# A new front stage: six patch buffers, S4 on VectorE alone, text normalised on ScalarE, Toeplitz blocks for both halves from one product

## The edit

SyncE keeps six patch buffers, and GpSimd six gathers in flight instead of three. The s10 product is made on VectorE. VectorE takes all patch statistics ahead of the text loop; in the loop it merges, takes statistics and normalises patch triples; ScalarE normalises the text tiles, from a scale and a bias that GpSimd makes in four small operations. The Toeplitz product is 128 columns wide and gives both halves, with a mask applied as the scale of the copy; the DMA copy is gone. The loops of this stage are unrolled.

```diff
+NXP, NGA = 6, 6
-            for s in range(2):
-                sp.dma_start(xP_sb[s], xP[s * P:(s + 1) * P, :]).then_inc(patch_loaded[s], 16)
...
+            for j in range(PT):
+                if j >= NXP:
+                    sp.wait_ge(S["patch_done"], j - NXP + 1)
+                sp.dma_start(xP_sb[j % NXP], xP[j * P:(j + 1) * P, :]).then_inc(patch_loaded[j % NXP], 16)
...
-            for n in range(4):
-                o = OT + quarter * n
-                sp.dma_start(A[64:128, o:o + quarter], A[0:64, o:o + quarter]).then_inc(toep_copied[n], 16)
...
 # GpSimd
-            g.add(tt(p4[0], over_m(v10r), ca_r, ALU.mult))
...
-            g(tt(p4[2], p4[2], p4[3], ALU.subtract))
+            def inv_std(q):
+                tt = nc.gpsimd.tensor_tensor
+                c = slice(3 * q, 3 * q + 3)
+                mean, var = [mv2[:, 6 * q:6 * q + 6].rearrange("p (s r) -> p s r", r=2)[:, :, r] for r in range(2)]
+                g = Link(pool, S["inv_step"], 3 * q)
+                pool.wait_ge(S["var_ready"], q + 1)
+                g(tt(veps[:, c], var, eps3[:, :], ALU.add))
+                g(tt(std2[:, c], veps[:, c], expo[:, :], ALU.pow))
+                g(tt(veps[:, c], mean, std2[:, c], ALU.mult))
+                tt(nmr[:, c], veps[:, c], neg3[:, :], ALU.mult).then_inc(S["rstd_ready"], 1)
+
+            def masked(k):
+                if k >= 2:
+                    pool.wait_ge(S["eT_psum"], k - 1)
+                for n in range(3 * k, 3 * k + 3):
+                    pool.wait_ge(gathered[n % NGA], 16 * (n // NGA) + 16)
...
+            for k in range(4):
+                masked(k)
+            for q in range(PT // 3):
+                inv_std(q)
+            for k in range(TRIPLES):
+                inv_std(PT // 3 + k)
+                if k + 4 < TRIPLES:
+                    masked(k + 4)
 # ScalarE
-                nc.scalar.activation(Tz[0:64, :, 2 * n:2 * n + 2], PS[0:64, 512 * (6 + n % 2):512 * (7 + n % 2)]
-                                     .rearrange("p (t h) -> p h t", t=2), ACT.Copy).then_inc(S["toep_ready"], 1)
+                for u in range(2):
+                    tt = 2 * n + u
+                    last = nc.scalar.activation(Tz[:, :, tt], bank(6 + n % 2, D, D * u), ACT.Copy, scale=keep_sb[:, tt:tt + 1])
+                last.then_inc(S["toep_ready"], 1)
...
+            def norm(q):
+                act.wait_ge(S["rstd_ready"], q + 1)
+                for j in range(3 * q, 3 * q + 3):
+                    nc.scalar.activation(x_tile(j), h_tile(j), ACT.Identity, bias=nmr[:, j:j + 1], scale=std2[:, j:j + 1])\
+                        .then_inc(S["xn_ready"], 1)
             for k in range(TRIPLES):
-                if 0 < k < TRIPLES - 1:
-                    text_copy(k + 1)
+                if k + 2 < TRIPLES:
+                    text_copy(k + 2)
                 for n in toeplitz_share(k):
                     toeplitz_copy(n)
+                if k >= 2:
+                    norm(PT // 3 + k - 2)
+            norm(PT // 3 + TRIPLES - 2)
+            norm(PT // 3 + TRIPLES - 1)
 # VectorE
-            for outr, outi, vr, vi in ((s00r, s00i, v00r, v00i), (s01r, s01i, v01r, v01i)):
+            for outr, outi, vr, vi in ((s00r, s00i, v00r, v00i), (s01r, s01i, v01r, v01i), (s10r, s10i, v10r, v10i)):
...
-            dve.wait_ge(S["s10_step"], 6)
-            q.add(v.tensor_reduce(s10r, p4[0], AX.X, add))
-            q(v.tensor_reduce(s10i, p4[2], AX.X, add))
...
+            for q in range(PT // 3):
+                dve.wait_ge(S["h_patch"], 3 * q + 3)
+                triple_stats(q)
+                if q:
+                    triple_aggr(q - 1)
...
+            for k in range(TRIPLES):
+                dve.wait_ge(S["text_done"], k + 1)
+                for n in range(3 * k, 3 * k + 3):
+                    v.scalar_tensor_tensor(out=h_tile(PT + n), in0=h_tile(PT + n), scalar=mk[:, n:n + 1],
+                                           in1=text_psum(k % 2, n % 3), op0=ALU.mult, op1=ALU.add).then_inc(S["h_text"], 1)
+                triple_aggr(PT // 3 + k - 1)
+                dve.wait_ge(S["h_text"], 3 * k + 3)
+                triple_stats(PT // 3 + k)
+                if k < PT // 3:
+                    patch_norm(k)
+            triple_aggr(PT // 3 + TRIPLES - 1)
 # TensorE
-                    last = t.matmul(PS[0:64, o:o + D], basis_sb[:, L - 1 - tt:2 * L - 1 - tt], kfT,
+                    last = t.matmul(PS[:, o:o + D], basis_sb[:, L - 1 - tt:3 * L - 1 - tt], kfT,
                                     start=True, stop=True)
...
             for k in range(TRIPLES):
-                if 0 < k < TRIPLES - 1:
-                    turn(k + 1, (k + 1) % 2)
+                if k + 2 < TRIPLES:
+                    turn(k + 2, k % 2)
                 if k >= 2:
-                    pe.wait_ge(S["h_text"], 6 * k - 9)
-                if k:
+                    pe.wait_ge(S["h_text"], 3 * k - 3)
                     project(k, k % 2, False)
                 for n in toeplitz_share(k):
                     toeplitz(n)
...
             pe.wait_ge(S["xn_ready"], TILES)
+            pe.wait_ge(S["toep_ready"], L // 2)
             for n in range(32):
-                if n % 8 == 0:
-                    pe.wait_ge(toep_copied[n // 8], 16)
```

More of the change, by code:

```diff
@@ L145, in build @@
         b4 = [a.rearrange("p (c m n) -> p c m n", c=2, n=NS) for a in big]
-        p4 = [A[:, OX + 2 * M * NS * n:OX + 2 * M * NS * (n + 1)].rearrange("p (c m n) -> p c m n", c=2, n=NS)
-              for n in range(4)]
         B = sb("ring_arena", [P, 4096])
         Wp_sb = B[:, 0:KC * D].rearrange("p (k d) -> p k d", d=D)
-        xP_sb = [B[:, 1536 + 768 * s:1536 + 768 * (s + 1)] for s in range(2)]
+        xP_sb = [A[:, ARENA - 768 * (s + 1):ARENA - 768 * s] for s in range(NXP)]
         E_AT = 1536 + 2 * 768
@@ L169, in build @@
         ones = sb("ones", [P, P])
-        basis_sb = sb("basis_sb", [P, 2 * L - 1])
+        basis_sb = B[:, 3840:3840 + 4 * L - 1]
+        keep_sb = basis_sb[:, 3 * L - 1:4 * L - 1]
         P12_sb = sb("P12_sb", [P, D])
@@ L178, in build @@
         stats = [sb(f"stats{s}", [P, 18]) for s in range(3)]
-        mv = [sb(f"mv{s}", [P, 6]) for s in range(3)]
-        veps = [sb(f"veps{s}", [P, 3]) for s in range(3)]
         eps3 = sb("eps3", [P, 3])
         expo = sb("expo", [P, 3])
-        rstd = [sb(f"rstd{s}", [P, 3]) for s in range(3)]
+        neg3 = sb("neg3", [P, 3])
         stats_all = sb("stats_all", [P, TILES * 12])
@@ L188, in build @@
         std2 = sb("std_all", [P, TILES])
+        nmr, veps = stats_all[:, 0:TILES], stats_all[:, TILES:2 * TILES]
         eps1 = sb("eps1", [P, 1])
@@ L276, in build @@
         names = """const_loaded patch_const_loaded s4_loaded ids_loaded gate_const_loaded
-            patch_done h_patch kf_zero kf_ready kfT_psum kfT_ready toep_done toep_ready s4_step ca_ready s10_step
-            idx_ready masks_ready e_ready eT_psum eT_ready text_done h_text lnp_step xn_ready text_step
+            patch_done h_patch kf_zero kf_ready kfT_psum kfT_ready toep_done toep_ready s4_step
+            idx_ready masks_ready e_ready eT_psum eT_ready text_done h_text ln_step xn_ready text_step
             conv_done silu_done h1_ready early_stats ln2_step var2_ready std2_ready
@@ L286, in build @@
             order_ready b2_loaded y_biased gelu_done mm1_done h_hi h_split mm2_done y_done
-            slot_free dve_tick pool_tick vart_ready rstdt_ready varp_ready rstdp_ready
-            vepst vepsp expo_ready""".split()
+            slot_free dve_tick pool_tick var_ready inv_step rstd_ready expo_ready""".split()
         S = {n: sem(n) for n in names}
-        toep_copied = [sem(f"toep_copied{n}") for n in range(4)]
-        patch_loaded = [sem(f"patch_loaded{s}") for s in range(2)]
-        gathered = [sem(f"gathered{s}") for s in range(3)]
+        patch_loaded = [sem(f"patch_loaded{s}") for s in range(NXP)]
+        gathered = [sem(f"gathered{s}") for s in range(NGA)]
         w_loaded = [sem(f"w_loaded{s}") for s in range(FIRST)]
@@ L342, in _ @@
                 sp.dma_start(rows[at_, :], zero_row[:, :].bitcast(I32)).then_inc(S["zero_rows"], 16)
-            quarter = L * D // 4
-            sp.wait_ge(S["toep_ready"], L // 2)
-            for n in range(4):
-                o = OT + quarter * n
-                sp.dma_start(A[64:128, o:o + quarter], A[0:64, o:o + quarter]).then_inc(toep_copied[n], 16)
             def expert(n):
@@ L385, in _ @@
             nc.gpsimd.memset(eps3[:, :], EPS)
+            nc.gpsimd.memset(neg3[:, :], -1.0)
             nc.gpsimd.memset(expo[:, :], -0.5).then_inc(S["expo_ready"], 1)
@@ L389, in _ @@
             for n in range(TT):
[L390 to L399, removed]
@@ L400, in _ @@
-            tt = nc.gpsimd.tensor_tensor
-            g.add(tt(p4[0], over_m(v10r), ca_r, ALU.mult))
[L402 to L405, removed]
-            g(tt(p4[2], p4[2], p4[3], ALU.subtract))
[L409 to L415, removed]
@@ L418, in masked @@
```

(93 more changed lines are left out.)

## What the kernel has to compute

```python
# patches: (64, 36, 768) @ W.T + b, class token ahead, + pos_embed
h = _L0_tok_ref(x, W, b, cls_token, pos_embed)
# text: adaptive embedding; emb0 rows as they are, emb1/emb2 rows (64 wide) through proj1/proj2, times sqrt(256)
h = jnp.concatenate([h, _L0_txt_ref(x_txt, emb0, emb1, emb2, proj1, proj2)], axis=1)   # (64, 114, 256)

def _s4_kernel(log_dt, inv_w_real, w_imaginary, B, P, C, L):      # once, on the weights
    cauchy = 1.0 / (z[None, None, :] - w[:, :, None])             # 256 x 16 x 33
    r = jnp.einsum('abhn,hnm->abhm', v, cauchy) * dt              # s00, s01, s10, s11
    k_f = r[:1, :1] - r[:1, 1:] * r[1:, :1] / (1 + r[1:, 1:])
    return jnp.fft.irfft(k_f * 2 / (1 + omega), n=L)[0, 0]        # causal filter, 64 taps x 256 channels

h = h + silu(causal_conv(layernorm(h), k) + layernorm(h) * D)     # along the 64 steps
h = h + moe(layernorm(h))                                         # 8 experts, 2 chosen, hidden 1024
```

## The kernel as it stood

| what | value |
|---|---|
| time, median of 3 runs | 1089.6 us (1089.44 to 1090.23) |
| profiled execution | 1093.42 us, span 1091.6 us |
| busy: TensorE, VectorE, ScalarE, GpSimd | 909.3, 704.3, 353.7, 496.8 us |
| VectorE busy in 100 to 150 us of the span | 41.53 of 50 us |
| TensorE busy in 110 to 140 us, granted clock | 24.87 of 30 us, 1.00 |
| granted clock in 90 to 100 us | 0.50 |
| statistics of one tile on VectorE (line 798), mean | 415 ns |
| TensorE's wait for patch loads (line 1145) | 16.0 us in all |

### One profiled run, no edit

The page is one execution under the profiler, slowest core; times in us unless marked ns, Lnnn a source line. Parts: engine busy times, 40 slices in busy tenths (PEclk is TensorE's granted clock), DMA queues, the critical chain, the costliest instruction groups (busy, mean ns, idle before and its releaser), DMA issues.

```text
span 1091.6 us, 27590 instructions
## 1 busy us (share of the span) xinstructions
PE 909.3 (83%) x8357; PEld 776.8 (71%) x8358; DVE 704.3 (65%) x1913; ACT 353.7 (32%) x680; POOL 496.8 (46%) x390
## 2 busy tenths in 40 slices
PE   6887867935513189999999999999999999999995
PEld 4664537934502178888888888888888888888884
DVE  8916894699689956666565757565655555565642
ACT  1102434635610043434343434232333333232321
POOL 5773440015400126565655556554546454545543
PEclk9996997965655589999999999999999999999998
DMA  6660034063390036565655555434444443444442
GB/s 183 182 158 1 1 68 88 3 228 122 128 227 8 9 91 133 111 130 114 131 116 127 118 127 108 83 65 80 71 78 68 78 75 71 73 72 78 69 67 29
DMA packets 128656, 102.89 MB, mean 94 GB/s; under 512 B 84219, under 2 KB 116354, under 8 KB 128226
## 3 DMA queue, kind: packets, MB, share of 16 engines
q0 software_dynamic: 26448, 39.21, 20.8%
q1 hardware_dynamic: 78460, 47.49, 17.6%
q10 hardware_dynamic: 23704, 15.65, 5.0%
HBM read 48.86 MB, written 32.49 MB: 75 GB/s over the span
## 4 chain that ended last, share of the span: by engine, by line
PE 66%; DVE 18%; DMA 5%; issue 4%; POOL 4%; ACT 1%; DVEq 1%; SPq 0%; POOLq 0%; ACTq 0%
PE PS L1290 11%; PE PS L1291 10%; PE PS L1292 10%; PE PS L1306 10%; PE PS L1305 10%; PE PS L1307 10%; DMA arena<-in_table,idx 4%; PE PS L1224 3%; DVE arena L1018 2%; DVE arena L904 2%; DVE arena L1017 2%; DVE stats L798 1%; POOL arena L393 1%; DVE stats_all L870 1%; DVE arena L808 1%
## 5 line engine op out<-in xcount | busy, mean ns | idle before, releaser
L476 POOL DMA_INDIRECT out_rows<-arena,sid x128 | 237.0, 1852 | 292.4 <-DVE arena L1108 254.8
L632 ACT ACTIVATE arena<-PS,b_sb 128x256 f32<-128x256 f32 x512 | 215.0, 471 | 436.8 <-PE PS L1292 432.9
L1290 PE MATMUL PS<-arena 128*128 128x256 f16 x1024 | 280.5, 274 | 32.2 <-DMA arena<-arena 18.9
L1291 PE MATMUL PS<-arena 128*128 128x256 f16 x1024 | 280.3, 274 | 0.0
L1292 PE MATMUL PS<-arena 128*128 128x256 f16 x1024 | 280.2, 274 | 0.0
L1306 PE MATMUL PS<-arena 128*128 x1024 | 279.1, 273 | 0.0
L1307 PE MATMUL PS<-arena 128*128 x1024 | 279.1, 273 | 0.0
L1305 PE MATMUL PS<-arena 128*128 x1024 | 279.1, 273 | 0.0
L1100 DVE SCALAR_TENSOR_TENSOR arena<-PS,arena 128x512 f32<-128x512 f32 x64 | 44.3, 691 | 245.0 <-issue 234.2
L462 POOL DMA_INDIRECT arena<-rows,sid x128 | 137.7, 1076 | 126.8 <-DVEq L1056 85.0
L1087 DVE TENSOR_TENSOR arena<-arena 128x512 f16<-128x512 f32 x256 | 177.7, 694 | 8.8
(11 more groups left out here) (222 smaller groups left out, 982.8 us busy)
## 6 DMA issues: line engine op xcount, KB each, us to landing
ring_arena<-in_wts SPq DMA_DIRECT2D x28, 512.0 KB, 3.8
out_rows<-arena ACTq DMA_DIRECT2D x1, 7296.0 KB, 24.5
ring_arena<-in_xP SPq DMA_DIRECT2D x18, 384.0 KB, 3.8
arena<-arena SPq DMA_DIRECT2D x4, 1024.0 KB, 13.5
rows<-arena ACTq DMA_DIRECT2D x1, 3840.0 KB, 14.1
rows<-arena ACTq DMA_DIRECT2D x1, 2304.0 KB, 10.2
arena<-in_wts SPq DMA_DIRECT2D x4, 512.0 KB, 5.7
arena<-rows,sid POOLq DMA_INDIRECT x128, 2.8
```

The costliest lines, as they stand in the source:

```text
L476: pool.indirect_dma_start(out, bass.IndirectOffsetOnAxis(ap=sid[:, c:c + 1], axis=0), ys[k % 2][:, D * u:D * (u + 1)], None, compute_op=AL ...
L632: nc.scalar.activation(hg[q][:, 256 * c:256 * (c + 1)], bank(2 + q, 256, 256 * c), ACT.Gelu, bias=b1_sb[:, bass.ds(e * FCH + (2 * q + c), 1)],
L1290: t.matmul(dst, hi, xhi[s][:, 256 * c:256 * (c + 1)], start=c == 0, stop=False)
L1291: t.matmul(dst, hi, xlo[s][:, 256 * c:256 * (c + 1)], start=False, stop=False)
```

## Timing with the edit

The edit saved 0.9% of the run time.

The changed kernel takes 1080.65 us (median of 4 runs, 1078.89 to 1081.5) against 1089.91 us before: ratio 0.991, 95% interval 0.9893 to 0.9927. It is faster by 9.3 us, about three times the forecast gain (3.1 us), and near the low end of the range.

A forecast was written before the change was run, and what follows sets the result against it. One chain up to the long product bounds the kernel: third text step near 98.4 us, eight rounds of 6.9 to 153.6, then 13.6, so the product starts near 167.2 against 170.9. Forecast 1086.5 us, range 1079 to 1098.

The forecast's parts named there:

- six operations of 1.25 us: S4 part: VectorE's 26.4 us wait for GpSimd's product goes, six operations are added, so the spectrum comes at 76.2 us, not 95.1.
- serial round: Text loop: each step runs merges, aggregate, inverse deviation, masks, turn, projection and hand-overs in series, about 6.9 us, eight rounds.
- nearly all given back: Start of the long product: of 19 us won on S4 little remains, 167.2 us against 170.9.
- hand-overs: Text loop: passing work between engines costs 0.5 us of each 6.9 us round.
- the third step's merges: Text loop: the third text step starts near 98.4 us; eight rounds from there bring the eleventh to 153.6.
- the tail: Between the eleventh text step and the long product: last steps, deviation and normalisation take 13.6 us.
- VectorE's patch statistics: Ahead of the text loop: statistics of all 18 patch tiles take about 10 us, so text starts at 86.
- Text normalisation on ScalarE: Text loop: moving it there takes work off VectorE, which then waits anyway; no size given.
- Six patch buffers bring the patches in ahead of that, off the path.: Before the text loop: patches arrive ahead of the S4 spectrum at 76.2 us, so they do not bound the chain.
- Removing the copy of the Toeplitz blocks: Before the long product: the copy to the other half ran beside the old tail, so its removal saves nothing by itself.
- The feared way: Text rounds: TensorE drops to 1.2 GHz, round 8.8 us, product at 182, kernel 1101 us; slower by over 0.2% had chance 0.33.

## Review

### Why the prediction was right in its course and short in its size

- **The main cause.** VectorE no longer waits for the S4 product s10 that GpSimd made. The kernel before with that product moved to VectorE alone took 1080.46 us (0.9899 of before), as much off as the whole change; the changed kernel with it put back on GpSimd took 1095.18 us (1.0035). The wait for the product was 26.4 us before; the spectrum reached TensorE at 95.1 us and now at 78.2 (16.9 us earlier). The forecast took the wait off, added six operations of 1.25 us and had 76.2: the form was right, the size 2 us too good.
- **The gain is partly given back by a serial round.** The prediction said so, and the trace shows every link: merges, aggregate, inverse deviation, masks, turn, projection, with gaps of under 0.1 us. Masking ahead of the inverse deviation, two calls swapped, took the round from 6.25 to 5.15 us and the kernel to 1070.4 us, 10 us under the changed kernel. There ScalarE is 94% busy.
- **The step that failed: how much is given back.** The prediction summed a round to 6.9 us and called the gain "nearly all given back". A round took 6.25 us on average ((145.09 - 101.32) / 7, between the projections of the fourth and the eleventh text step) and 6.19 us in the late ones. Of the 0.7 us between 6.9 and 6.19 the hand-overs are the largest part: outside the inverse deviation, whose 1.8 us had its own in it, they took 0.2 us and not 0.5. Merges, aggregate, inverse deviation and masks were each about 0.1 us shorter than their terms. Over eight rounds that is 5.1 us. The other two terms were long as well: the third step's merges began at 96.3 us (forecast 98.4) and the tail took 12.1 us (13.6). Together 5.1 + 2.1 + 1.5 = 8.7 us, which is the forecast start of the product, 167.2, less the measured 158.46. In the traces the product starts 12.5 us earlier than before, so 12.5 of the 16.9 us arrived; the medians differ by 9.3, as the profiled execution of before was 3.5 us above its median. The forecast time has a small slip too: a product 3.7 us earlier makes 1089.6 - 3.7 = 1085.9 us, and the 0.6 us up to 1086.5 have no term.
- **What held the third text step.** The prediction put VectorE's patch statistics, "about 10 us", ahead of the text. They took 6.9 us (77.8 to 84.7), and that made good the late spectrum. But VectorE then idled 4.9 us ahead of the third step's merges: GpSimd had seven inverse deviations to make in a row (80.2 to 91.8 us) before the masks, and TensorE's projection of that step stands behind the turn that needs these masks. The forecast of 98.4 us gives no term for them, so its closeness to 96.3 is in part luck.
- **Text normalisation on ScalarE.** The prediction called it work off an engine that then waits, and it is less than that: it adds two small GpSimd operations (0.5 us) to every round. With the normalisation on VectorE again the round took 5.61 us and the kernel 1074.38 us, 6 us less.
- **"Six patch buffers bring the patches in ahead of that, off the path."** In the changed kernel they do (last patch at 73.0 us, spectrum at 78.2). But they are a condition of the gain, not a side matter. With two buffers the changed kernel took 1094.87 us, TensorE waited 21.7 us for patch loads, and some patches ran at the lower clock; with two buffers and three gathers in flight it took 1084.46 us. In the kernel before with the s10 product on VectorE, six buffers gave 3 us more (1077.59 us). The Trainium skill, DMA: Bandwidth & Descriptors, "Queues, rings and completion order", has each DMA engine go round between the queues that have work, packet by packet; that a patch load took 4.5 us to land beside six gathers and 3.8 in the kernel before (medians of 18), with a DMA share of 0.96 against 0.73 in 20 to 30 us, agrees with that.
- **Removing the copy of the Toeplitz blocks** was said to save nothing by itself. It was not tried alone, but the trace of before bears it out. The copy runs from 154 to 175 us, across the start of the product, and that start waited for VectorE's last normalisation (line 808 of the kernel before), and from the product's start to the end both kernels take the same time (920.7 and 920.0 us):

```profile
PE PS L1224 <- DVE arena L808: 12.4, 1, 12.4
```

- **The feared way.** The prediction gave a third of its chances to a slower kernel, above all by a drop of TensorE to 1.2 GHz in the idle parts of the rounds. In the trace of the changed kernel it did not come: the granted clock was 1.00 from 100 to 150 us with TensorE busy 6.7 to 8.5 of each 10 us. It was 0.56 in 90 to 100 us, after 6.2 us of idleness, where one projection of three tiles took 2.57 us instead of 1.31, and it fell again in the idle time ahead of the product. But the fear was not empty. In the changed kernel with s10 back on GpSimd two projections inside the same loop took 2.5 and 2.6 us, and their rounds 7.5 and 7.7 us instead of 6.35 and 6.19; in the profiled execution with two buffers and three gathers one did. What decides whether a round drops is not shown. The windows of the kernel after:

```profile
90.00:100.00 10.00, 7.20 (x21) 5.75 (x21) 4.82 (x17) 2.27 (x5) 4.38 (x12) 0.56 0.00 1
...
110.00:120.00 10.00, 6.70 (x31) 4.65 (x30) 5.83 (x22) 8.47 (x17) 5.23 (x12) 1.00 0.00 0
```

### What to carry to other kernels

Before work is moved between engines, follow the order in which each engine issues it: a prefetch that stands behind a result of the current step (masks behind an inverse deviation) turns a pipeline into a serial round, and swapping two calls was worth as much as the whole restructuring. Take the wait first and alone: one moved product gave the full gain, and of the rest the six patch buffers were worth some 3 us beside three gathers in flight, but 14 us beside six. When a round is summed from rows, take the starts of successive operations rather than durations plus hand-overs.

### What the runs showed of the hardware that was not expected

A small VectorE operation can be held up by GpSimd. In the kernel after, GpSimd made eight masks ahead of the text, in 68.13 to 70.04 and in 74.28 to 76.18 us. VectorE's timeline, 60 to 100 us, with GpSimd's first four masks from its own:

```profile
68.13 1.91 POOL L404 TENSOR_TENSOR ring_arena<-arena,mk 128x192 f32<-128x192 f32 x4
```

```profile
68.15 1.52 DVE L749 TENSOR_TENSOR arena<-arena 128x66 f32<-128x66 f32 x1
69.60 0.54 DVE L750 TENSOR_TENSOR arena<-arena 128x66 f32<-128x66 f32 x1
...
70.97 0.23 DVE L749 TENSOR_TENSOR arena<-arena 128x66 f32<-128x66 f32 x1
...
74.47 0.37 DVE L762 TENSOR_SCALAR arena<-arena 128x66 f32<-128x66 f32 x1
```

Line 749, with two operands in SBUF, takes 0.23 us once GpSimd is done and took 1.52 beside its masks. Six such operations took 3.2 us beside the first masks and 2.0 beside the second, and 1.2 us when GpSimd was idle. That is 2.8 us in all: in the kernel before with s10 moved alone, where the masks began only at 74.4 us, VectorE had the spectrum at 74.9 us, here at 77.7. It covers the 2 us by which the spectrum came later than forecast. The Trainium skill, GPSIMD Engine Reference, "Key points", says that GpSimd shares its SBUF interfaces with VectorE, with contention for instructions with two SBUF inputs; these rows agree. The operation of line 762, on a tensor and constants, was slower too, 0.37 us, against 0.20 in that other kernel.

With two patch buffers, three more gathers in flight cost some 10 us by the medians (1094.87 against 1084.46 us). The granted clock is part of the picture: 0.66 in 20 to 30 us, where TensorE waited for its patches, against 1.00 in the kernel before. But the profiled execution with three gathers, 1094.84 us long, had 0.83 there, so the lower clock does not need the six gathers.
